# A graph network's first aggregation: 64 of 392 edge blocks taken off the indirect loads and sorted with their weights

### Which function is being tuned?

```python
# stage one: gather at dst, weight, sum at src
x = layernorm(x + segment_sum(x[dst] * edge_weight[:, None], src, 12500))
# stage two: gather at src, an 8-256-256 network of edge_attr_8 gives 4 8x8 matrices per edge,
# a tensor product with edge_attr_4, sum at dst
h = relu(edge_attr_8 @ (fc_w1 / sqrt(8))) * sqrt(2)
w = (h @ (fc_w2 / 16)).reshape(E, 4, 8, 8)
x = layernorm(x + segment_sum(product(x[src], edge_attr_4, w), dst, 12500) / sqrt(E / N))
```

### Which lines change?

The first 64 blocks (`HB`) leave the path of message, store and pull; 328 blocks (`NA`) stay on it, in six groups. The 32,768 edges of the 64 blocks are sorted as one set, with `src` above `dst` in the key and the weight as a second array that is moved along: each exchange has a comparison, a minimum, a maximum, two predicated copies on DVE and one copy on ACT, in place of a minimum and a maximum. The set's 113 exchanges are spread from step 84 on, at most two per step, over about 60 steps. After that the 64 sorted blocks are put between the others (`HTAKES`), one in four steps up to step 266 and then 33 in the last 58 steps. Such a block broadcasts its targets with PE transposes (`hrows`), compares them with 384 row numbers on DVE (`hpick_ones`), picks rows of `x`, held in SBUF as three bf16 parts, with PE (`hpick`), turns them back (`hjoin`), weights them on ACT (`hsend`), and then goes through the same sum at `src`. The one-hot columns get four buffers in place of two; the PSUM banks of the other path go from two to one from the block `lone` on.

```diff
@@ -37,7 +37,10 @@
 PARTS = 7
 PJ = NJ // PARTS
 CHUNK = 4
-SIZES = (32, 48, 64, 64, 64, 64, 56)
+HB = 64
+NA = NSB - HB
+HWIN = 3
+SIZES = (32, 48, 62, 62, 62, 62)
 BEGIN = [sum(SIZES[:g]) for g in range(len(SIZES) + 1)]
 GROUPS = len(SIZES)
 COLS = 256
...
+
+
+HBEGIN = 84
+HNAMES = ["build"]
+for k_ in range(1, 9):
+    HNAMES += [("row", k_, d) for d in range(k_ - 1, -1, -1)] + ([("flip", k_)] if k_ < 8 else [])
+for k_ in range(9, 16):
+    HNAMES += [("in", k_)] + [("across", k_, d) for d in range(k_ - 1, 7, -1)]
+    HNAMES += [("back", k_)] + [("row", k_, d) for d in range(7, -1, -1)] if k_ < 15 else [("halves",)]
+HNAMES += ["split", "lowest", "rel"]
+HPOS = {n: i for i, n in enumerate(HNAMES)}
+HFOLD = {n: i for i, n in enumerate(filter(is_fold, HNAMES))}
+HCOPY = {n: i for i, n in enumerate(filter(is_exchange, HNAMES))}
+HSTEP = {}
+for n_ in HNAMES:
+    i_ = len(HSTEP) and max(HSTEP.values())
+    if not HSTEP:
+        i_ = HBEGIN
+    elif is_fold(n_) or sum(is_exchange(m) for m in HSTEP if HSTEP[m] == i_) == 2:
+        i_ += 1
+    HSTEP[n_] = i_
+HREADY = max(HSTEP.values()) + 3
+SPREAD = NA - SIZES[-1]
+HTAKES = list(range(HREADY, SPREAD, 4))
+HTAKES += [SPREAD + (NA - 4 - SPREAD) * n // (HB - len(HTAKES)) for n in range(HB - len(HTAKES))]
+
+
+def order_a(i):
+
+    return i + sum(at < i for at in HTAKES)
+
+
+def order_h(h):
+
+    return HTAKES[h] + 1 + h
+
+
+def hfrom(b):
+
+    return sum(is_exchange(n) for n in HNAMES[:HPOS[b]]) % 2
 
 
...
+        lone = made(HBEGIN) - 2
+
+        def bank(a):
+
+            return a % 2 if a < lone else 0
+
+        def bank_use(a):
+
+            return a - 1 if a < lone else a
...
@@ -526,14 +619,14 @@
                     for r in range(SLOTS):
                         eng.wait_ge(s_stored[r], 16 * slot_uses(BEGIN[g + 1], r))
                 if s >= SLOTS:
-                    eng.wait_ge(s_acc0, s - SLOTS + 1)
+                    eng.wait_ge(s_acc0, order_a(s - SLOTS) + 1)
                 for t in range(T):
                     at = column(g, u, t)
                     nc.gpsimd.indirect_dma_start(
                         out=gat[:, q, t, :], out_offset=None, in_=msgs[g],
                         in_offset=bass.IndirectOffsetOnAxis(ap=pull_i[g % 2][:, at:at + 1], axis=0),
                     ).then_inc(s_pull[q], 16)
-            for s in range(NSB):
+            for s in range(NA):
                 pull(s)
 
...
+                if s >= 4:
+                    eng.wait_ge(s_acc0, s - 3)
+                nc.scalar.activation(oh0[s % 4], sq0, ACT.Relu, scale=-1.0, bias=onescol[:, :])\
                     .then_inc(s_oh0a, 1)
 
...
+            def payload(i):
+
+                for n in HNAMES:
+                    if HSTEP[n] == i and is_exchange(n):
+                        b = hfrom(n)
+                        eng.wait_ge(s_hsort, HPOS[n])
+                        nc.scalar.activation(hwgt[1 - b], hwgt[b], ACT.Copy).then_inc(s_hcopy, 1)
+
+            def hturn_out(h):
+
+                eng.wait_ge(s_hpick, h + 1)
+                if h > 0:
+                    eng.wait_ge(s_hmps, h)
+                nc.scalar.activation(hturn, hpay_ps[0:NSPLIT * D, :], ACT.Copy).then_inc(s_hturn, 1)
+
+            def hsend(h):
+
+                eng.wait_ge(s_hmps, h + 1)
+                if h > 0:
+                    eng.wait_ge(s_acc0, order_h(h - 1) + 1)
+                for t in range(T):
+                    at = hcolumn(h, t)
+                    last = nc.scalar.activation(hmsg[:, t, :], hmsg_ps[:, t, :], ACT.Copy,
+                                                scale=hwgt[hfrom("split")][:, at:at + 1])
+                last.then_inc(s_hmsg, 1)
 
             eng.wait_ge(s_w, 16)
             for a in range(made(0)):
                 clean(a)
                 make(a)
             one_hots(0)
-            for i in range(NSB):
+            for i in range(NA):
                 if i + 1 < SIZES[0]:
                     one_hots(i + 1)
+                if i in HTAKES:
+                    hsend(HTAKES.index(i))
+                if i + 1 in HTAKES:
+                    hturn_out(HTAKES.index(i + 1))
                 for a in range(made(i), made(i + 1)):
                     make(a)
-                split(i % U, i // U)
+                for n in pieces(i):
+                    split(n % U, n // U)
+                if i == SIZES[0] + 4:
+                    pieces_of_x()
+                payload(i)
 
             def comb_out(n, s, k):
                 eng.wait_ge(L[n]["comb_ps"], after(s))
...
+            def sum_rows(n, rows):
+
+                if n < SIZES[0]:
+                    eng.wait_ge(s_oh0a, n + 1)
+                else:
+                    eng.wait_ge(s_oh0, n + 1 - SIZES[0])
+                if n >= 2:
+                    eng.wait_ge(s_added0, n - 1)
+                for t in range(T):
+                    last = nc.tensor.matmul(ps_acc[n % 2][t * D:(t + 1) * D, 0:WIN0], rows[:, t, :],
+                                            oh0[n % 4][:, t, :], start=True, stop=True)
+                last.then_inc(s_acc0, 1)
+
             def scatter(s):
-                q = s % SLOTS
...
+            def hfold(i):
+
+                for k in range(9, 16):
+                    for way in ("in", "back"):
+                        if HSTEP.get((way, k)) == i:
+                            b = hfrom((way, k))
+                            eng.wait_ge(s_hsort, HPOS[(way, k)])
+                            eng.wait_ge(s_onet, lone)
+                            eng.wait_ge(s_sent, lone)
+                            for c in range(2):
+                                nc.tensor.transpose(hkey_ps[:, c * P:(c + 1) * P], hkeys[b][:, c * P:(c + 1) * P], ident[:, :])
+                                last = nc.tensor.transpose(hpay_ps[:, c * P:(c + 1) * P], hwgt[b][:, c * P:(c + 1) * P],
+                                                           ident[:, :])
+                            last.then_inc(s_hfold, 1)
+                if HSTEP["lowest"] == i:
+                    eng.wait_ge(s_hsort, HPOS["lowest"])
...
+            def hrows(h):
+
+                eng.wait_ge(s_hsort, len(HNAMES))
+                if h > 0:
+                    eng.wait_ge(s_hone, h)
                 for t in range(T):
-                    last = nc.tensor.matmul(ps_acc[s % 2][t * D:(t + 1) * D, 0:WIN0], gat[:, q, t, :],
-                                            oh0[:, s % 2, t, :], start=True, stop=True)
-                last.then_inc(s_acc0, 1)
+                    at = hcolumn(h, t)
+                    last = nc.tensor.transpose(hkey_ps[:, t * P:(t + 1) * P], hdst[:, at:at + 1].to_broadcast([P, P]),
+                                               ident[:, :])
+                last.then_inc(s_hrow, 1)
+
+            def hpick(h):
+
+                eng.wait_ge(s_hone, h + 1)
+                eng.wait_ge(s_hxs, 4)
+                if h > 0:
+                    eng.wait_ge(s_hturn, h)
+                for v in range(HWIN):
+                    last = nc.tensor.matmul(hpay_ps[0:NSPLIT * D, :], hxs[:, v, :, :].rearrange("p m f -> p (m f)"),
+                                            hone[:, v, :], start=(v == 0), stop=(v == HWIN - 1))
+                last.then_inc(s_hpick, 1)
+
+            def hjoin(h):
+
+                eng.wait_ge(s_hturn, h + 1)
+                if h > 0:
+                    eng.wait_ge(s_hmsg, h)
+                for t in range(T):
+                    last = nc.tensor.matmul(hmsg_ps[:, t, :], hturn[:, t * P:(t + 1) * P], stack[0:NSPLIT * D, :],
+                                            start=True, stop=True)
+                last.then_inc(s_hmps, 1)
 
             def make(a):
-                if a < NSB:
+                if a < NA:
                     one_hot_turn(a)
                 if a > 0:
                     pick(a - 1)
@@ -855,15 +1050,24 @@
                 if a < SIZES[0]:
                     fold(0, a)
                 make(a)
-            for i in range(NSB):
+            for i in range(NA):
                 scatter(i)
                 g = group_of(i)
                 if g + 1 < GROUPS:
                     fold(g + 1, i - BEGIN[g])
+                hfold(i)
+                if i in HTAKES:
+                    hjoin(HTAKES.index(i))
+                if i + 1 in HTAKES:
+                    hpick(HTAKES.index(i + 1))
+                if i + 2 in HTAKES:
+                    hrows(HTAKES.index(i + 2))
                 for a in range(made(i), made(i + 1)):
                     make(a)
-                if i == NSB - 2:
-                    eng.wait_ge(s_step, 6)
+                if i in HTAKES:
+                    hscatter(HTAKES.index(i))
+                if i == NA - 2:
+                    eng.wait_ge(s_step, 9)
                     nc.tensor.matmul(fold_ps[0][0:1, 0:1], ext[:, 4:5], onescol[:, :], start=True, stop=True)\
                         .then_inc(s_flagps, 1)
 
...
+            def compare(n, rels, at):
+
+                if n >= 4:
```

(182 more changed lines are left out.)

106 lines of the change are left out of this document (64 added, 42 removed).

### What did one profiled run look like?

One profiled execution on the slowest core, in us unless ns is written; L12 is line 12 of the kernel. 1 busy time (PEld: TensorE's weight loads), 2 busy tenths in 40 slices (PEclk: granted clock), 3 DMA queues, 4 the chain that ended last, 5 costly groups with the idle time before them and its releaser, 6 DMA issues. The chain is left out here.

```text
span 4236.6 us, 75046 instructions
## 1 busy us (share of the span) xinstructions
PE 3230.4 (76%) x18609; PEld 2348.1 (55%) x18609; DVE 3078.0 (73%) x6607; ACT 2361.0 (56%) x7377; POOL 3022.7 (71%) x3170
## 2 busy tenths in 40 slices
PE   7888867767767756632268888888888888888887
PEld 6656645445435434410056666666666666666666
DVE  6768777567567667633338888888888888888885
ACT  5874323323223322200028888888888888888883
POOL 0767777777777777777737777777777777777772
PEclk9999999999999999999999999999999999999996
DMA  2122212212212111111111111111111111111110
GB/s 69 38 42 42 45 36 39 40 34 41 39 35 41 37 35 37 37 27 23 22 58 28 27 30 27 27 30 27 27 27 30 27 27 30 27 27 29 28 27 20
DMA packets 256850, 141.99 MB, mean 34 GB/s; under 512 B 120112, under 2 KB 248056, under 8 KB 256520
## 3 DMA queue, kind: packets, MB, share of 16 engines
q0 software_dynamic: 100352, 51.58, 9.3%
q1 hardware_dynamic: 156296, 88.12, 7.5%
HBM read 100.89 MB, written 38.54 MB: 33 GB/s over the span
## 5 line engine op out<-in xcount | busy, mean ns | idle before, releaser
L532 POOL DMA_INDIRECT gat<-msgs,sh_sb x1568 | 1524.6, 972 | 593.5 <-issue 472.6
L545 POOL DMA_INDIRECT gat<-nodes,gidx x1568 | 1481.8, 945 | 488.0 <-issue 419.1
L907 PE MATMUL ps_w<-w2s,hT 128*128 128x256 f32 x6272 | 1421.6, 379 | 2.2 <-DVE prod L1273 2.2
L907 PEld LDWEIGHTS ps_w<-w2s,hT 128*128 128x128 f32 x6272 | 1192.7, 190 | 203.8 <-issue 3.2
L1148 DVE TENSOR_SCALAR sh_sb<-sh_sb 128x320 f32<-128x320 f32 x1440 | 488.9, 400 | 393.0 <-PE ps_d L844 223.9
L808 PE MATMUL ps_w<-xwin,oht 128*128 128x32 f32 x3136 | 730.3, 397 | 8.8 <-ACT oht L639 8.8
L808 PEld LDWEIGHTS ps_w<-xwin,oht 128*128 128x128 f32 x3136 | 716.5, 333 | 13.6 <-ACT oht L639 12.5
L1279 DVE TENSOR_REDUCE red<-prod 128x192 f32<-128x1536 f32 x392 | 682.8, 1742 | 0.2
L639 ACT ACTIVATE oht<-ps_w 128x512 f32<-128x512 bf16 x392 | 234.9, 599 | 762.1 <-PE ps_w L799 762.1
L702 ACT ACTIVATE hT<-ps_h 128x512 f32<-128x512 f32 x784 | 425.6, 594 | 250.3 <-PE ps_h L896 227.1
L646 ACT ACTIVATE comb<-ps_w,wgt 128x32 f32<-128x32 f32 x1568 | 322.7, 289 | 367.2 <-PE ps_w L808 366.1
(11 more groups left out here) (115 smaller groups left out, 2572.4 us busy)
## 6 DMA issues: line engine op xcount, KB each, us to landing
hs<-es_split SPq DMA_DIRECT2D x294, 96.0 KB
msgs<-comb SPq DMA_DIRECT2D x392, 64.0 KB
gat<-msgs,sh_sb POOLq DMA_INDIRECT x1568
gat<-nodes,gidx POOLq DMA_INDIRECT x1568, 2.4
es_split<-es_b SPq DMA_DIRECT2D x147, 64.0 KB
xwin<-x SPq DMA_DIRECT2D x392, 16.0 KB
es_sb<-es SPq DMA_DIRECT2D x49, 128.0 KB, 2.2
sh_sb<-sh SPq DMA_DIRECT2D x8, 392.0 KB, 6.0
```

Source lines behind the costliest of these rows:

```text
L532: nc.gpsimd.indirect_dma_start(out=gat[:, q, t, :], out_offset=None, in_=msgs[g], in_offset=bass.IndirectOffsetOnAxis(ap=pull_i[g % 2][:, ...
L545: nc.gpsimd.indirect_dma_start(out=gat[:, q, t, :], out_offset=None, in_=table, in_offset=bass.IndirectOffsetOnAxis(ap=gidx[:, q, t:t + 1] ...
L907: last = nc.tensor.matmul(ps_w[:, at, t % 2 * HID:(t % 2 + 1) * HID], hT[:, k % 2, c, t * P:(t + 1) * P], w2s[:, c, :], start=(c == 0), st ...
```

### How long did it take before?

| what | before |
|---|---|
| median of 3 runs (range) | 4235.31 us (4234.64 to 4236.34) |
| the profiled execution's own time, its span | 4238.45 us, 4236.6 us |
| busy over the span: PE, PEld, DVE, ACT, POOL | 3230.4, 2348.1, 3078.0, 2361.0, 3022.7 us |
| mean granted clock of TensorE | 0.992 |
| indirect loads of stage one (L532), of stage two (L545) | 1568 and 1568 |

### Did it help?

Faster: a run takes 4.0% less time than it did.

The changed kernel takes 4067.11 us (median of 4 runs, 4062.68 to 4067.18) against 4235.64 us: a ratio of 0.9596, with a 95% interval of 0.9584 to 0.9609, or 168.5 us less. The forecast was 4017 us, 219 us less. The span of the profiled execution went from 4236.6 to 4065.4 us. Behind the end of stage one's last load the two profiled executions take 2111.5 and 2108.5 us, so the gain lies in stage one.

What follows compares the result with a forecast made beforehand. Stage one was taken as bound by POOL's indirect loads: 4235 - 323 (loads removed) + 95 (sort) + 10 (chains between PE, DVE and ACT) = 4017 us, range 3950 to 4100 us.

Steps and rivals of the forecast that it cites:

- The saving: Stage one's load path: 256 of 1568 loads go, 64 blocks at 5.05 us, 323 us less.
- The sort: Sorting steps of stage one: 6.6 us a step against 5.06, over about 60 steps some 95 us given back.
- DVE's work: Sorting steps: two exchanges at 2.65 us on top of DVE's 3.35 us make a step of 6.0 us.
- the wait for ACT's copy: Sorting steps: DVE waits about 0.6 us more per step for the weights' copy, queued behind ACT's other work.
- The inserted blocks: Behind the sort: about 3.6 us of DVE each, fitting at 17 of 20 us; 10 us allowed for chains.
- The last part: End of stage one: 33 inserted blocks fall where DVE was mostly idle, busy 37%.
- The first group: Blocks 0 to 32, the start of stage one: the prediction's sum has no term for them.

### Why was the forecast near, and which of its terms were off?

The time fell because stage one is paced by the indirect loads that POOL (GpSimd) issues, and 256 of 1568 were taken away. With the 64 blocks left out, neither sorted nor inserted, the kernel took 0.9303 of the time before, 295 us less. Each indirect load keeps POOL for 0.95 to 1.02 us in the mean of a stretch, and where POOL waits for nothing the next one starts 0.30 us later: in the kernel before one load per 1.26 us in the middle of the stage and 1.25 us in its last part, in the changed one 1.30 and 1.25 us behind the sort. (The Trainium skill, "DMA: Bandwidth & Descriptors", section "SWDGE vs HWDGE vs iDMA", says that a core of GpSimd computes the descriptors of such DMAs in software; the trace agrees as far as it shows POOL occupied for about 1 us per load.)

Point by point:

- The saving was put at 64 blocks of 5.05 us, 323 us. The blocks that are no longer there had taken 320.6 us. Right.
- The sort was put at 95 us of delay over about 60 steps: with two exchanges per step, each with five operations on DVE and a copy of the weights on ACT, DVE becomes slower than POOL. Measured: 100.5 us over 63 blocks, 6.70 us each where 5.11 had been. Of the forecast, DVE's work at 6.0 us per step against 5.06 is 56 us, and the wait for ACT's copy at 0.6 us per step 36 us, 92 us together. Without ACT's copy the steps took 5.99 us each, 55.6 us over the kernel before, with DVE busy for 257 of 270 us: this part was right. The wait was undersized, 45 us in place of 36. It is long because ACT's copy stands in its queue behind the weighting of the picked rows, which waits for PE, which waits for one-hot rows that DVE makes earlier in the same step. With no weights moved at all the steps took 90 us less.
- The inserted blocks were allowed 10 us for chains between the engines, on DVE's work of about 3.6 us each, which was to fit into the loads' time. The work came out near that: from 1300 to 1640 us DVE was busy 282.0 us over 261 loads, 4.32 us per block of four, where the kernel before had 3.35, so some 3.9 us per inserted block. The 10 us failed: the 119 steps with one inserted block in four took 30.1 us more. About 5 us are the blocks' own, seen with the weights left out of the sort. Another 8 us are there with the 64 blocks left out, where the loads themselves are longer. The other 17 us vanish when the weights are left out of the sort, so they are an after-effect of it: in these steps loads wait 22.9 us for PE's scatters, and 7.9 us when only the keys are sorted. The last part, 34 inserted blocks in 57 steps, was free, as forecast: 308.6 us against 309.9.
- The first group of 32 blocks was taken as unchanged, and that is the other step that failed: it took 20.1 us longer though neither sort nor inserted blocks lie there. The change also moved the addition of the sums ahead of the one-hot rows in DVE's program, and the forecast gave that no term. The addition waits for PE's scatter, so PE's transposes then waited 22.7 us for one-hot rows from 130 to 280 us, 7.2 us in the kernel before. With the one-hot rows put first again in these 32 steps alone the kernel got 15 us faster and that wait fell to 5.5 us. With them first in all steps the kernel took 0.9451 of the time before, 61 us better than the change as made. The other 5 us of the first group were not isolated.

So of the 50 us between 4017 us and 4067 us, 20 are the first group, which had no term in the sum, 20 the undersized term of the inserted blocks, 5 the sort and 2 the saving; the rest lies between this account and the difference of the medians. The forecast was near because its two large terms, the saving and the sort, held with their mechanisms; what it missed all went one way.

### What carries over to other kernels?

Work taken off the engine that paces a stage came off the time nearly in full here; what replaced it was paid for where an engine's work for a step, with its waits, is longer than the pacing engine's step. Here 113 exchanges in about 60 steps cost 100 us, at 6.70 us a step against 5.11, and 34 inserted blocks in 57 steps, where DVE was busy for 127 of 160 us, cost nothing. In a loop where each engine walks its program in order, look first at what an instruction that waits for another engine stands ahead of: moving the additions behind the one-hot rows was worth 61 us, more than a third of what the change itself gained.

### What did the runs show of the hardware?

The mean granted clock of the page fell from 0.992 to 0.888, and TensorE was not slower for it. The records of the clock begin at its first change, at 2205 us in the kernel before and at 1065 us in the changed one, and the stretch ahead is shown as 1.00. The matmuls say otherwise. Windows of the changed kernel, the clock third from the end:

```profile
1040.00:1060.00 20.00, 16.12 (x89) 10.57 (x86) 17.30 (x52) 5.95 (x22) 13.18 (x14) 1.00 0.20 37
1287.00:1296.00 9.00, 7.31 (x75) 5.00 (x74) 5.97 (x17) 4.91 (x21) 6.87 (x8) 1.00 0.30 69
1297.00:1300.00 3.00, 2.96 (x20) 2.34 (x20) 3.00 (x7) 1.26 (x5) 2.39 (x3) 0.50 0.22 47
```

and the same eight matmuls in its timeline within these three stretches:

```profile
1041.45 1.86 PE L942 MATMUL ps_w<-xwin,oht 128*128 128x32 f32 x8
...
1289.47 1.03 PE L942 MATMUL ps_w<-xwin,oht 128*128 128x32 f32 x8
...
1297.44 1.86 PE L942 MATMUL ps_w<-xwin,oht 128*128 128x32 f32 x8
```

In the kernel before they look like this in the middle of stage one, where the page shows 1.00:

```profile
1000.55 1.86 PE L808 MATMUL ps_w<-xwin,oht 128*128 128x32 f32 x8
```

1.86 us is the pace at a granted clock of 0.50 (1.2 GHz), 1.03 us that at 1.00 (2.4 GHz). The mean of one of these matmuls is 397 ns both from 1000 to 1800 us of the kernel before and from 600 to 1050 us of the changed one. So TensorE ran at the lower level in stage one of both kernels wherever these matmuls were looked at ahead of the first record, and the change brought short stretches at the upper one; the first came after PE had been busy for 29.7 of 34 us. Within one pick of an inserted block the starts of the 512-column bf16 matmuls lie 426 to 455 ns apart at a recorded 0.50 and 215 to 254 ns at 1.00. (The Trainium skill, "TensorE: Matmul & The Clock Gate", section "Wait — 56ns, not 53.3ns?", gives 426.7 and 215.7 ns from start to start for back-to-back matmuls of 512 columns at the two levels; the shortest distances in the trace agree.)

A predicated copy of 128x128 values costs by the shape of its access: with runs of one or two values the medians of the two copies are 436 and 487 ns, with runs of four or more 290 to 304 ns, while minimum, maximum and comparison have medians of 283 to 293 ns with any. Of the sort's 113 exchanges 40 are of the short kind.
